# Routing of a mixture-of-experts layer moved into the attention layer before it, batch by batch

### What is the reference?

```python
x = x + tanh(g_xattn[1]) * L1_xattn(ctx_1024, layernorm(x), mask, ...)   # 16 heads of 16
x = x + tanh(g_ffn[1]) * L1_ffn(layernorm(x), gate_w, gate_b, w1, w3, w2)

def L1_ffn(h, gate_w, gate_b, w1, w3, w2):      # T = 4096 tokens, 8 experts, top 2
    logits = h @ gate_w + gate_b
    probs = softmax(logits)
    top_w, top_idx = top_k(probs, 2)
    top_w = top_w / sum(top_w)
    combine[token, top_idx] = top_w             # zero elsewhere
    out_e = (silu(h @ w1[e]) * (h @ w3[e])) @ w2[e]
    return sum_e combine[:, e] * out_e
```

### What was edited?

- Each expert gets a fixed region of 4096 rows in `expert_in` (34816 rows with the slack, instead of 9984), so a row's position no longer depends on the totals of all tokens. A running count by expert (`prior`) goes from batch to batch.
- Layer norm, logits, top two, ranks, labels and positions of a batch are done in steps 5 to 13 of the units that follow its attention, on 4 tiles at a time, with two tiles to a turn of the shared PSUM bank. Its 8 scatters follow in steps 14, 15, 18 and 19; those of the last batch stand in the block that remains between attention and experts. The attention's stream is lengthened by 10 units that hold only such steps.
- `out` is written batch by batch in the attention.
- The remaining block computes, for each of the 39 blocks, its expert and its first row in the region; the expert stage reads that row number from a table.
- The blank fill becomes 34 DMAs spread over the tiles of the first layer.
- The attention's `parts` go from two buffers to one, and the experts' `silu` and `gated` are placed in `X`.

```diff
-ROWS = NBLK * BLK
+ROWS = NE * T + NE * BLK
 BT = BLK // P
 WIDE = D + 2
-PER_ZERO = 6
+PER_ZERO = 8
...
+PIECES = ROWS // P // PER_ZERO
 Ahead = namedtuple("Ahead", "wq wkv cT scale4 shift4 mask_q mask_k bias3 loaded bias3_in")
+
+
+Routing = namedtuple("Routing", "XN pos coef ends_at region labelled scattered")
...
-                    reps = ROWS // P // PER_ZERO
-                    sp.dma_start(xs_dram.rearrange("(p r) d -> p (r d)", p=P).rearrange("p (k n) -> p k n", k=reps),
-                                 blank[:, :, :].rearrange("p r d -> p (r d)").unsqueeze(1)
-                                 .broadcast_to([P, reps, PER_ZERO * WIDE])).then_inc(z_out, 16)
+                for k in range(PIECES * (t - TPB) // (NT - TPB), PIECES * (t - TPB + 1) // (NT - TPB)) if t >= TPB else ():
+                    sp.dma_start(xs_dram[k * P * PER_ZERO:(k + 1) * P * PER_ZERO].rearrange("(p r) d -> p r d", p=P),
+                                 blank[:, :, :]).then_inc(z_out, 16)
...
-FIRST_UNIT, LAST_UNIT = -16, NUNITS + 5
+FIRST_UNIT, LAST_UNIT = -16, NUNITS + 15
...
+def step_of(unit, step):
+
+    b, u = divmod(unit - step, UNITS)
+    return b - 1 if u == 0 and 1 <= b <= BATCH else None
+
+
 def bank_m_events(unit):
 
     early, late = [], []
+    for i in range(2):
+        if step_of(unit, 7 + i) is not None:
+            early.append(("turn", 2 * step_of(unit, 7 + i) + i))
+            late.append(("logits", 2 * step_of(unit, 7 + i) + i))
+    if step_of(unit, 11) is not None:
+        late.append(("ranks", step_of(unit, 11)))
...
+def scatter_rows(pool, routing, xs, k, j):
+
+    pool.indirect_dma_start(out=xs, out_offset=bass.IndirectOffsetOnAxis(ap=routing.pos[:, k, j:j + 1], axis=0),
+                            in_=routing.XN[:, j, :], in_offset=None).then_inc(routing.scattered, 16)
+
+
+def relabel(dve, routing, b):
+
+    dve.wait_ge(routing.scattered, 16 * (2 * TPB * b + TPB))
+    dve.tensor_copy(routing.XN[:, :, D], routing.coef[:, 1, :]).then_inc(routing.labelled, 1)
...
-        parts = [[sb(f"part{k}{p}", [P, 2, 2, SEQ], BF16) for k in range(3)] for p in range(2)]
+        parts = [sb(f"part{k}", [P, 2, 2, SEQ], BF16) for k in range(3)]
+        XN, pos, coef = routing.XN, routing.pos, routing.coef
...
+                b = step_of(unit, 6)
+                if b is not None:
+                    sp.wait_ge(m_free, m_freed["output", TPB * b + TPB - 1])
+                    sp.dma_start(out[b].rearrange("(t p) d -> p t d", p=P), X[:, TPB * b:TPB * (b + 1), :]).then_inc(x_out, 16)
+            sp.wait_ge(x_out, 16 * BATCH)
...
+            def gate_deviations(b):
+                tiles = slice(TPB * b, TPB * (b + 1))
+                pool.wait_ge(g_stats, b + 1)
+                pool.tensor_tensor(mu_rs[:, 1, tiles], var_eps[:, tiles], half[:, tiles], ALU.pow).then_inc(g_rstd, 1)
+
+            def scatter(b, k, j):
+                pool.wait_ge(routing.labelled, TOPK * b + k + 1)
+                pool.wait_ge(pos_done, b + 1)
+                scatter_rows(pool, routing, xs, k, j)
...
+                if step_of(unit, 5) is not None:
+                    gate_deviations(step_of(unit, 5))
+                for k in range(TOPK):
+                    for i in range(2):
+                        b = step_of(unit, 14 + 4 * k + i)
+                        if b is not None and b < BATCH - 1:
+                            scatter(b, k, 2 * i)
+                            scatter(b, k, 2 * i + 1)
...
+                elif what == "turn":
+                    pe.wait_ge(g_xn, 2 * n + 2)
+                elif what == "logits":
+                    pe.wait_ge(gate_in, 32)
+                    pe.wait_ge(g_xT, n + 1)
+                elif what == "ranks":
+                    pe.wait_ge(cnt_done, n + 1)
...
+                elif what == "turn":
+                    for i in range(2):
+                        for c in range(KC):
+                            mm = pe.transpose(ps_m[:, i * D + c * P:i * D + (c + 1) * P], XN[:, 2 * (n % 2) + i, c * P:(c + 1) * P], ident_f[:, :])
+                elif what == "logits":
+                    for i in range(2):
+                        for c in range(KC):
+                            mm = pe.matmul(ps_m[:, i * NE:(i + 1) * NE], xT[:, i, c, :], gw[:, c, :], start=(c == 0), stop=(c == KC - 1))
+                elif what == "ranks":
+                    counts = cnt[:, :, :].rearrange("p t e -> p (t e)")
+                    pe.matmul(ps_m[:, 0:TPB * NE], before_b[:, :], counts, start=True, stop=True)
+                    mm = pe.matmul(ps_m[:, TPB * NE:2 * TPB * NE], ones_b[:, :], counts, start=True, stop=True)
...
-                wait(act, spread_in, 16 * READS * (n // TPB - 1))
+                wait(act, hi_out, 16 * (n // TPB))
...
+            def copy_turned(n):
+                act.wait_ge(m_ready, m_use["turn", n] + 1)
+                if n:
+                    act.wait_ge(m_ready, m_use["logits", n - 1] + 1)
+                act.activation(xT[:, :, :, :].rearrange("p i c n -> p (i c n)"), ps_m, ACT.Copy).then_inc(g_xT, 1)
...
+            def gate_stats(b):
+                steps.wait()
+                for t in range(TPB * b, TPB * (b + 1)):
+                    steps.done(dve.bn_aggr(mu_rs[:, :, t], stats[:, t, :]))
+                steps.wait()
+                tiles = slice(TPB * b, TPB * (b + 1))
+                dve.tensor_scalar_add(var_eps[:, tiles], mu_rs[:, 1, tiles], 1e-5).then_inc(g_stats, 1)
+
+            def gate_normalise(b):
+                dve.wait_ge(g_rstd, b + 1)
+                wait(dve, routing.scattered, 16 * TOPK * TPB * b)
+                for j in range(TPB):
+                    t = TPB * b + j
+                    dve.tensor_scalar(XN[:, j, 0:D], tile_of(X, t), col(mu_rs, 0, t), col(mu_rs, 1, t),
+                                      ALU.subtract, ALU.mult).then_inc(g_xn, 1)
+
+            def gate_logits(n):
+                dve.wait_ge(m_ready, m_use["logits", n] + 1)
+                i = 2 * (n % 2)
+                dve.tensor_tensor(L[:, i:i + 2, :], ps_m[:, 0:2 * NE].rearrange("p (i e) -> p i e", e=NE),
+                                  gb[:, :].unsqueeze(1).broadcast_to([P, 2, NE]), ALU.add).then_inc(m_free, 1)
+
+            def best(logit, top, index, one):
+
+                do(dve.tensor_reduce(top[:, :], logit[:, :, :], AX.X, ALU.max))
+                do(dve.tensor_tensor(tmp[:, :, :], logit[:, :, :], wide(top), ALU.is_lt))
+                do(dve.scalar_tensor_tensor(out=key[:, :, :], in0=tmp[:, :, :], scalar=float(NE), in1=number, op0=ALU.mult, op1=ALU.add))
+                do(dve.tensor_reduce(index[:, :], key[:, :, :], AX.X, ALU.min))
+                do(dve.tensor_tensor(one[:, :, :], number, wide(index), ALU.is_equal))
+
+            def gate_first(b):
+                dve.wait_ge(m_free, m_freed["logits", 2 * b + 1])
+                best(L, m1, i1, one1)
+
+            def gate_second(b):
+                do(dve.scalar_tensor_tensor(out=lower[:, :, :], in0=one1[:, :, :], scalar=-3.0e38, in1=L[:, :, :], op0=ALU.mult, op1=ALU.add))
+                best(lower, m2, i2, one2)
+
+            def gate_counts(b):
+                wait(dve, e2_done, b)
+                wait(dve, m_ready, m_use["ranks", b - 1] + 1 if b else 0)
+                dve.tensor_tensor(cnt[:, :, :], one1[:, :, :], one2[:, :, :], ALU.add).then_inc(cnt_done, 1)
+                dve.tensor_tensor(dm[:, :], m2[:, :], m1[:, :], ALU.subtract).then_inc(gap, 1)
+
+            def gate_ranks(b):
+
+                by_tile = ps_m[:, 0:2 * TPB * NE].rearrange("p (k t e) -> p k t e", k=2, e=NE)
+                dve.wait_ge(m_ready, m_use["ranks", b] + 1)
+                do(dve.tensor_copy(prior[:, 0, :], prior[:, TPB, :]))
+                for j in range(TPB):
+                    do(dve.tensor_tensor(prior[:, j + 1, :], prior[:, j, :], by_tile[:, 1, j, :], ALU.add))
+                do(dve.tensor_tensor(key[:, :, :], by_tile[:, 0], prior[:, 0:TPB, :], ALU.add))
+                dve.sem_inc(m_free, 1)
+
+            def gate_labels(b):
+                dve.wait_ge(e2_done, b + 1)
+                wait(dve, routing.scattered, 16 * TOPK * TPB * b)
+                do(dve.tensor_scalar_add(den[:, :], e2[:, :], 1.0))
+                do(dve.reciprocal(share[:, :], den[:, :]))
+                do(dve.tensor_scalar(coef[:, 0, :], share[:, :], tg[:, 3:4], None, ALU.mult))
+                do(dve.tensor_tensor(coef[:, 1, :], coef[:, 0, :], e2[:, :], ALU.mult))
+                do(dve.tensor_copy(XN[:, :, D + 1].bitcast(I32), token[:, TPB * b:TPB * (b + 1)]))
+                dve.tensor_copy(XN[:, :, D], coef[:, 0, :]).then_inc(routing.labelled, 1)
+
+            def gate_positions(b):
+                for k, one in enumerate((one1, one2)):
+                    do(dve.tensor_tensor(tmp[:, :, :], key[:, :, :], one[:, :, :], ALU.mult))
+                    do(dve.tensor_reduce(rows_of[:, k, :], tmp[:, :, :], AX.X, ALU.add))
```

(139 more changed lines are left out.)

162 lines of the change are left out of this document (47 added, 115 removed).

### Where does the old version spend its time?

How to read it: one execution, slowest core, us unless ns; L and a number is a source line. 1 busy time by engine, 2 the same in 40 slices (tenths; PEclk the granted TensorE clock), 3 DMA queues, 4 the chain that set the end, 5 groups by cost and what they waited for, 6 DMA issues and landing times. The chain is left out here.

```text
span 2247.0 us, 35668 instructions
## 1 busy us (share of the span) xinstructions
PE 1944.0 (87%) x12020; PEld 1380.3 (61%) x12086; DVE 1575.9 (70%) x3208; ACT 1060.8 (47%) x2039; POOL 917.3 (41%) x671
## 2 busy tenths in 40 slices
PE   5788898886589999999999997503999999999998
PEld 2566666664223434434344344503999999999998
DVE  7999999994566666666666663612777777777775
ACT  2233443333345565555655552102566555665564
POOL 6988888882533332333333101073222222222222
PEclk8999999998789999999999997556999999999999
DMA  7100000000414134041432402053666666666661
GB/s 282 57 8 10 10 8 11 16 23 23 113 38 113 63 75 115 30 109 41 104 91 49 90 1 76 26 190 103 223 225 222 209 223 230 215 226 224 221 224 58
DMA packets 136412, 245.78 MB, mean 109 GB/s; under 512 B 12955, under 2 KB 90863, under 8 KB 134770
## 3 DMA queue, kind: packets, MB, share of 16 engines
q1 hardware_dynamic: 125164, 218.92, 32.2%
q0 software_dynamic: 10624, 25.26, 3.0%
q10 hardware_dynamic: 518, 0.27, 0.0%
HBM read 201.96 MB, written 45.76 MB: 110 GB/s over the span
## 5 line engine op out<-in xcount | busy, mean ns | idle before, releaser
L1322 DVE CUSTOM_DVE_ANT_0 x_dump<-x_ps,x_bias_q 128x512 bf16<-128x512 f32 x512 | 353.1, 690 | 136.3 <-PE x_ps L1050 123.6
L1203 ACT ACTIVATE x_PT<-x_ps 128x512 f32<-128x512 f32 x512 | 289.9, 601 | 226.8 <-PE x_ps L1065 223.6
L1757 POOL DMA_INDIRECT out_dram<-e_y,e_label x78 | 79.0, 1013 | 366.6 <-DVE e_y L1909 354.7
L1853 ACT ACTIVATE e_silu<-m_ps 128x256 f32<-128x256 f32 x312 | 118.7, 380 | 231.6 <-PE m_ps L1790 231.6
L1050 PE MATMUL x_ps<-x_KS,x_QS 96*128 96x512 bf16 x512 | 199.2, 390 | 11.9 <-DVE x_mx L1322 11.5
L1065 PE MATMUL x_ps<-x_QS,x_KS 98*128 98x512 bf16 x512 | 195.4, 382 | 10.4 <-DMA x_QS<-x_rows 6.0
L1892 DVE TENSOR_TENSOR e_gated<-e_silu,m_ps 128x256 f32<-128x256 f32 x312 | 120.4, 416 | 102.1 <-ACT e_silu L1853 97.6
L1790 PE MATMUL m_ps<-e_x_lo,m_hi 128*128 128x256 f32 x640 | 180.9, 283 | 1.5 <-DVE e_x_lo L1877 1.5
L1790 PE MATMUL m_ps<-e_x_hi,m_lo 128*128 128x256 f32 x640 | 180.9, 283 | 0.0
L1790 PE MATMUL m_ps<-e_x_hi,m_hi 128*128 128x256 f32 x640 | 180.7, 282 | 0.0
L1064 PE MATMUL x_ps<-x_bias_k,x_ident_b 128*128 128x512 bf16 x446 | 170.9, 383 | 11.2 <-DMA x_QS<-x_rows 11.1
(11 more groups left out here) (291 smaller groups left out, 5516.2 us busy)
## 6 DMA issues: line engine op xcount, KB each, us to landing
m_raw<-in_L_ffn_w_dram SPq DMA_DIRECT2D x117, 1024.0 KB, 5.1
parts<-x_part SPq DMA_DIRECT2D x24, 512.0 KB, 3.7
expert_in<-a_blank SPq DMA_DIRECT2D x1, 10062.0 KB, 28.4
e_x<-expert_in SPq DMA_DIRECT2D x39, 258.0 KB, 5.5
next_mask_k<-in_maskT_dram SPq DMA_DIRECT2D x32, 256.0 KB, 2.6
next_mask_q<-in_mask_dram SPq DMA_DIRECT2D x29, 256.0 KB, 2.8
x_KS<-parts SPq DMA_DIRECT2D x16, 384.0 KB, 10.9
x_QS<-parts SPq DMA_DIRECT2D x8, 576.0 KB, 6.5
```

Of the source, the lines that this page charges most:

```text
L1203: act.activation(PT[unit % 2][:, k, :], ps_st[e % 3], ACT.Exp, scale=DH ** -0.5).then_inc(exp_done, 1)
L1322: dve.tensor_tensor_reduce(out=dump[:, :], in0=ps_max[m % 2], in1=bias_q[b % 2][:, q, :], scale=1.0, scalar=NEG, op0=ALU.add, op1=ALU.max, ...
L1853: act.activation(silu[f % 2][:, :], ps_h[f % 4][:, 0:BLK], ACT.Silu).then_inc(silu_done, 1)
```

### How fast was the old version?

| what | value |
|---|---|
| time, median of 3 runs | 2252.15 us (2250.95 to 2252.95) |
| time of the profiled execution | 2248.76 us |
| its span | 2247.0 us |
| TensorE busy in the span | 1944.0 us (87%) |
| VectorE / ScalarE / GpSimd busy | 1575.9 / 1060.8 / 917.3 us |
| blank fill of `expert_in` | 10062 KB, one DMA, 28.4 us to landing |

### Did it help?

Faster: a run takes 3.0% less time than it did.

| | before | after |
|---|---|---|
| time, median | 2251.55 us (4 runs) | 2184.71 us (4 runs, 2182.26 to 2187.65) |
| ratio, 95% interval | | 0.9704, 0.9687 to 0.9721 |
| span of the profiled execution | 2247.0 us | 2180.5 us |
| last statistics of the attention end | 1385.8 us | 1432.9 us |
| first load of expert rows | 1548.15 us | 1480.96 us |

The kernel became 3% faster. The three stretches add up: the block between attention and experts went from 162.4 to 48.1 us (-114.3), the attention ended 47.1 us later, the experts changed by 0.7 us: -66.5 us, as in the spans.

A forecast was written before the change was run, and what follows sets the result against it. The prediction took TensorE to bound the attention, and only order, no engine, the stretch before the experts. Saving 105 us there and paying 30 us in the attention gave -75 us, so 2177 us, range 2155 to 2205.

The forecast's parts named there:

- a saving of 105 us between attention and experts: Stretch from the attention's last statistics to the first expert rows: 57 us would stand where 162 stood.
- a cost of 30 us in the attention: Routing moved into the attention: 4 to 4.5 us a batch for seven batches.
- The chain of the last batch and the table of blocks: After the attention: 12 us of vector operations, 8 us of handovers, 5 us for the table, 25 us together.
- The landing of the second set of weights: Before the expert stage: 26.8 us from experts known to weights landed, formerly hidden behind the scatters, now exposed and ending last.
- the 5 us to enter the expert stage: Between the weights' landing and the expert stage: 5 us, part of the 57 us that remain.
- TensorE's added work: Routing on TensorE in the attention: at most 2.7 us a batch at full clock, from 41.0 us at clock 0.53.
- The waits: TensorE in the attention waits for ScalarE's copy, twice a batch, and for the counts: about 0.5 to 1 us each.
- some delay: VectorE's lumps of routing work in the attention, given no size of their own within 4 to 4.5 us a batch.
- The blank fill of 36 MB instead of 10: Goes into the first layer, whose DMA queues are mostly idle: no cost.
- The expert stage: After the routing block: does the same 39 blocks, so no change.

### Why was the prediction right, and which steps were mis-sized?

The forecast was 2177 us with a range of 2155 to 2205, by a saving of 105 us between attention and experts and a cost of 30 us in the attention. Measured were 2184.71 us, a saving of 114.3 and a cost of 47.1 us. Direction and main mechanism held. Both terms of the sum were mis-sized, the saving by 9 us too little and the cost by 17 us too little, so their errors partly cancelled: the sum missed by 8 us, and that it came so close is in part luck.

**Main cause of the outcome.** Routing all tokens at once was a serial stretch of 162.4 us between the two stages that TensorE bounds. Two parts of it left. The 64 indirect DMAs that scatter the rows go out one by one on GpSimd, 1.26 us apart, with the rows' second coefficients written in between; that, with the last landing and GpSimd's drain, held the expert stage from 1480.8, when the weights had landed, to 1548.15 us. With 56 of them left out of the kernel before (most rows then never reach the experts, whose 39 blocks run all the same), the expert rows were loaded at 1484.4 us and the kernel took 2186.3 us instead of 2249.95. The other part is the chain of logits, selections and prefix sums ahead of the scatters: from the attention's last statistics to the table of blocks it was 68.3 us for 32 tiles and is 23.2 us for the last 4; this part is read from the two traces, no run changed it alone.

**What stays there (forecast 57 us, measured 48.1).** The chain of the last batch and the table of blocks were forecast at 25 us and took 23.2. The landing of the second set of weights was forecast 26.8 us behind the table, as before; it took 23.7. That it now ends last was right: with that set loaded later, the stretch was 42.1 us, 6.0 less. The term that missed is the 5 us to enter the expert stage. They had no row of their own; the nearest one in the trace of before is the gap of 7.2 us between the last scatter's end and the first load of rows. But the records of that gap show that the scatters had landed at 1542.4 us and that GpSimd then took 5.3 us to drain at the end of the block. In the changed kernel GpSimd has finished its eight scatters long before the weights land, nothing of that is on the path, and the entry takes 1.2 us.

**What the attention pays (forecast 4 to 4.5 us a batch, 30 us; measured 47.1 us).** This is the step that was too small. The attention is one stream of units, 16 to each of its 8 batches, both counted from 0; the routing of a batch stands in units 5 to 14 of the next 16.

- TensorE's added work is paid nearly in full, since TensorE bounds the attention; that reasoning held. Transposes and logits are 0.54 + 1.06 us in each of two units, 3.2 us a batch, and these units grew by 2.8 us together. The forecast had at most 2.7 us, by scaling the time at clock 0.53 to full clock. That gives back too much: the eight logit matmuls of two tiles took 1.84 us at half clock and 1.06 at full, not half. With the logit matmuls doubled, the kernel was 15.0 us slower (2202.0 against 2187.0), and where the clock stayed full the two units grew by just the 0.9 us that were added to each.
- The waits, forecast at 0.5 to 1 us each, two for ScalarE's copy of the turned (transposed) tiles and one for the counts of rows by expert, came in another form. In batches 1 to 5 TensorE waited for the copy once, in unit 7, for 1.6 us, and for the counts, in unit 11, for 1.1 us. But in the same units of the kernel before it had waited 0.4 to 2.1 us for the DMA that brings `x_QS`, an operand of the scores, and that wait is gone from them. So the new waits mostly took the place of old ones, and unit 11 grew by only 0.4 us. In batches 6 and 7 no wait for the copy came: transposes, products with the values and logits follow one another without a gap (1380.53, 1381.07, 1382.05 us), and the products stand in the time of the copy.
- VectorE's pieces were forecast as "some delay". They are the mis-sized term: about 4.5 us of the 7.5 us that each of batches 1 to 5 grows by (1.8 in each of units 10 and 14, 0.5 in unit 6, 0.4 in unit 11). VectorE is busy 65% of the attention in the kernel before, but the share is no measure of the slack at the place where a piece is put. The selection and the positions stand ahead of the split of the maxima in units 10 and 14, each about 1.1 us long, and TensorE waits for the maxima behind it.
- A little under half of what those two units grew by is an overlap that the forecast did not think of. The split, delayed by the piece, met a subtraction on GpSimd and took 1.0 to 1.2 us instead of 0.17 to 0.18, ten times, never in the kernel before. The subtraction stands where it stood, 1.2 us into the unit; the split moved to it. With GpSimd's subtraction made to wait for the split, the two engines' operations had their normal lengths, these units were 0.7 to 1.0 us shorter each, and the kernel took 2176.6 us (the changed kernel 2184.7). With the pieces moved to other units the long splits went as well and the kernel took 2175.1 us, but 1.3 us came back in the unit behind them. The Trainium skill, "SBUF — State Buffer", section "Who interferes with whom", says that a VectorE instruction with two inputs in SBUF contends with a GpSimd instruction that reads SBUF, that one in a 2-port mode contends with GpSimd too, and that whichever issues first holds the shared port pair for the whole instruction while the other fully blocks. The trace agrees for the eight long splits with two inputs: each began 0.06 to 0.22 us after the subtraction and ended 0.03 us after it. The other two have one input and behave the same (began 0.02 us after the subtraction, ended at 907.71 against 907.68); that they ran in a 2-port mode is not shown by any run.
- In the last batch, which has no such subtraction and no projections of a later batch beside it, only TensorE's work was paid: its units 7 and 8 grew by 2.9 us together, and the others that the routing uses by nothing.

**What was rightly taken as free.** The blank fill of 36 MB instead of 10: the first unit's exponential starts at 645.4 us instead of 643.3, but at 642.6 to 644.4 in the other kernels with the same fill. The expert stage: 699.6 us instead of 698.9, with row numbers from a table.

**What stays open.** The 47.1 us are not all routing: 3.6 us stand ahead of it, and two stretches at half clock add 1.7 and 1.9 us (last section). Their number differs from execution to execution: in two profiles of the same changed kernel the 127 units from the first exponential of the first unit to that of the last took 764.5 and 771.5 us. Why the copy and the DMA waits fall as they do was not tried. In unit 6 TensorE waits 0.35 us for a maximum where the layer norm's piece stands on VectorE; no run moved that piece.

### What carries over to other kernels?

When a serial step is spread over the loop before it, price it in that loop's own terms: what the bounding engine gets is paid almost in full (here 2.8 of 3.2 us a batch), and what a half-idle engine gets is paid wherever it stands ahead of an operation that the bounding engine waits for. Look up, in the trace of before, what the other engines do at the instants into which the delayed operations move: here a piece of 1.1 us moved a 0.17 us operation of VectorE into one of GpSimd and cost 1.8 us. And what the removed step had hidden (here the second set of weights) becomes the new end: size it before counting the saving.

### What did the runs show of the hardware?

GpSimd took 5.3 us to drain at the end of the block that had issued 64 indirect DMAs. The wait of the kernel before, and its GpSimd records in that gap (start us, us; the last scatter's issue, the wait for the landings, the drain, the release of the other engines):

```profile
POOL e_y L1761 <- POOLq L1464: 7.2, 1, 7.2
```
```
1539.99 0.96 GpSimd DMA_INDIRECT
1542.44 0.05 GpSimd COMPARE_BRANCH (scattered >=)
1542.61 5.29 GpSimd DRAIN
1548.03 0.02 GpSimd EVENT_SEMAPHORE
```

With 8 scatters instead of 64 in the same block the drain took 0.72 us. What it waits for was not tried.

In the attention TensorE's granted clock fell to half (1.2 of 2.4 GHz) for 3.4 us at a time, from 655 us on once in the kernel before and 2 and 7 times in the two profiles of the changed kernel, where each costs its unit 1.5 to 1.9 us. Two windows of the changed kernel's batch 2, the stand before the fall and the fall:

```profile
906.70:908.70 2.00, 0.00 (x0) 0.00 (x0) 1.90 (x4) 1.00 (x3) 1.92 (x2) 1.00 0.97 113
910.30:913.70 3.40, 3.40 (x13) 1.28 (x5) 1.62 (x8) 0.49 (x1) 0.00 (x0) 0.52 0.36 116
```

TensorE stood still for 2 us, waiting for the long split; soon after it ran at half clock while busy all the time, and this unit grew by 3.7 us where its neighbours grew by 1.8. With TensorE's wait shortened to 1.05 us by the wait on GpSimd, the fall was not in this unit, but others appeared in units 7 and 8 of four batches, so no run here shows that the overlap causes them.
